# One group of eight units of keys instead of two of four in the softmax sums of each pair's second chunk of queries

## The edit

Chunk 1 has eight units of keys, 0 to 7: 0 to 4 with all 512 queries, 5, 6 and 7 with the last 384, 256 and 128. Before, they made two groups: 0 to 3 over 512 queries, and 4 to 7 over the last 384 queries, with the first 128 queries of unit 4 summed directly. Now one group holds all eight over 512 queries: unit 4 is added to the running sum like 1, 2 and 3, then 5, 6 and 7 to their parts of it, and nothing is summed directly. The groups are given in a table; those of chunks 0, 2 and 3 in it are the groups that the loop before made.

```diff
+ADDED_UP = (((0, 1, 2, 3),),
+            ((0, 1, 2, 3, 4, 5, 6, 7),),
+            ((0, 1, 2, 3), (4, 5), (6,), (7, 8), (9, 10, 11)),
+            ((0, 1, 2, 3), (4, 5, 6), (7,), (8, 9), (10, 11, 12)))
+
+
 def sum_groups(c):
-    units = key_units(c)
-    spans = [((lo - c * (TG // BLK)) * BLK, (lo - c * (TG // BLK) + n) * BLK) for _, lo, n, _, _ in units]
-    groups, i = [], 0
-    while i < len(units):
-        members, direct = [i], []
-        start, end = spans[i]
-        adds = []
-        while len(members) < GROUP and i + 1 < len(units):
-            a, b = max(start, spans[i + 1][0]), min(end, spans[i + 1][1])
-            if b - a < 2 * BLK:
-                break
-            if len(members) == 1:
-                direct += [(i, start, a - start), (i, b, end - b)]
+    spans = [((lo - c * (TG // BLK)) * BLK, (lo - c * (TG // BLK) + n) * BLK) for _, lo, n, _, _ in key_units(c)]
+    groups = []
+    for members in ADDED_UP[c]:
+        start, end = spans[members[0]]
+        adds, direct = [], []
+        for i in members[1:]:
+            a, b = max(start, spans[i][0]), min(end, spans[i][1])
+            if not adds:
+                direct += [(members[0], start, a - start), (members[0], b, end - b)]
                 start, end = a, b
-            i += 1
-            members.append(i)
             adds.append((i, a, b - a))
             direct += [(i, spans[i][0], a - spans[i][0]), (i, b, spans[i][1] - b)]
         if not adds:
-            direct = [(i, start, end - start)]
-        direct = [d for d in direct if d[2] > 0]
-        groups.append((tuple(members), (start, end - start) if adds else None, adds, direct))
-        i += 1
+            direct = [(members[0], start, end - start)]
+        groups.append((members, (start, end - start) if adds else None, adds, [d for d in direct if d[2] > 0]))
     return groups
```

## The computation

```python
# B, S, D = 2, 2048, 1024; 32 query heads of 32, 8 key/value heads
bmask = (kb <= qb) & ((qb - kb < 16) | ((kb + 1) % 8 == 0))     # blocks of 64
scores = jnp.einsum('bqhd,bkhd->bhqk', q, k) * SM_SCALE
scores = jnp.where(mask[None, None], scores, jnp.finfo(scores.dtype).min)
probs = jax.nn.softmax(scores, axis=-1)
ctx = jnp.einsum('bhqk,bkhd->bqhd', probs, v)
...
x = x + s * g          # s: attention's output, g: silu of the feed-forward part
```

## The kernel as it stood

| | kernel before |
|---|---|
| median of 3 runs | 2933.45 us |
| profiled execution, its time | 2933.94 us |
| profiled execution, its span | 2932.1 us |
| busy over the span | PE 95%, DVE 75%, Pool 58%, ACT 51% |
| stretch 900 to 1100 us (attention): busy of 200 us | PE 194.68, Pool 167.14, DVE 154.51, ACT 132.12 |
| the same stretch: granted TensorE clock | 0.97 |
| stretch 1111 to 1132 us (chunk 2 of one pair): busy of 21 us | PE 20.72, Pool 20.92, DVE 17.63, ACT 13.17 |
| waits, 900 to 1680 us: PE and its weight loads for `added` | 6.6 us in 8 waits, 13.0 us in 24 |

### Profiler output for the unedited kernel

How to read it: one execution, slowest core, us unless ns; L and a number is a source line. 1 busy time by engine, 2 the same in 40 slices (tenths; PEclk the granted TensorE clock), 3 DMA queues, 4 the chain that set the end, 5 groups by cost and what they waited for, 6 DMA issues and landing times. The chain is left out here.

```text
span 2932.1 us, 63900 instructions
## 1 busy us (share of the span) xinstructions
PE 2779.2 (95%) x19905; PEld 1254.7 (43%) x19905; DVE 2212.4 (75%) x4844; ACT 1501.7 (51%) x3241; POOL 1712.5 (58%) x698
## 2 busy tenths in 40 slices
PE   6999999949999999999999999999999699999999
PEld 3555555514444434434444444344344244444444
DVE  6878778768878778868778787788687677657875
ACT  3333333215766666666667666666666333333332
POOL 1333333316878978878978788789788222222222
PEclk9999999969999999999999999999999799999999
DMA  8444443334211220222022102202220333365565
GB/s 271 159 148 145 148 146 119 101 70 140 43 27 26 43 47 6 46 44 43 13 44 43 32 21 47 44 14 39 44 43 13 105 119 113 117 226 211 212 218 178
DMA packets 142846, 268.79 MB, mean 92 GB/s; under 512 B 17249, under 2 KB 58337, under 8 KB 140578
## 3 DMA queue, kind: packets, MB, share of 16 engines
q1 hardware_dynamic: 119458, 214.10, 26.7%
q10 hardware_dynamic: 23040, 50.34, 4.7%
HBM read 155.06 MB, written 109.05 MB: 90 GB/s over the span
## 5 line engine op out<-in xcount | busy, mean ns | idle before, releaser
L1314 ACT ACTIVATE probs<-bank 128x512 f32<-128x512 f32 (+6 forms) x2368 | 990.5, 489 | 515.7 <-PE bank L1476 508.4
L1271 POOL TENSOR_TENSOR added<-probs 128x2048 f32<-128x2048 f32 (+3 forms) x176 | 607.2, 3454 | 233.6 <-ACT probs L1314 225.9
L1476 PE MATMUL bank<-q_stack,k_stack 97*128 97x512 f16 (+6 forms) x2368 | 696.5, 330 | 27.5 <-issue 20.8
L1363 DVE TENSOR_REDUCE partial<-bank 128x1 f32<-128x512 f32 (+2 forms) x923 | 575.7, 663 | 182.7 <-PE bank L1455 182.0
L1358 DVE CUSTOM_DVE_ANT_0 bank<-bank,mask_wide 128x512 f32<-128x512 f32 (+3 forms) x1064 | 601.6, 612 | 127.0 <-PE bank L1455 123.5
L1455 PE MATMUL bank<-k_stack,q_stack 96*128 96x512 f16 (+4 forms) x2633 | 641.4, 317 | 37.1 <-DMA v_slot<-v_parts 34.0
L1275 POOL TENSOR_TENSOR added<-added,probs 128x2048 f32<-128x2048 f32 (+2 forms) x208 | 664.8, 3196 | 12.5
L2058 PE MATMUL bank<-w_first,mats 128*128 128x512 f16 x2304 | 511.7, 381 | 21.9 <-DVE mats L1912 17.5
L1487 PE MATMUL bank<-probs,v_slot 128*32 128x512 f32 (+6 forms) x4736 | 487.7, 491 | 2.9 <-ACT probs L1314 2.9
L1773 POOL TENSOR_TENSOR result<-tile,shared 128x512 f32<-128x512 f32 x128 | 166.8, 1310 | 474.3 <-DVE tile L1923 235.2
L729 POOL TENSOR_TENSOR rotated<-by_cos,by_sin 128x512 f32<-128x512 f32 x80 | 138.5, 1731 | 412.6 <-DVE by_sin L979 412.6
(11 more groups left out here) (159 smaller groups left out, 3116.6 us busy)
## 6 DMA issues: line engine op xcount, KB each, us to landing
q_stack<-q_parts SPq DMA_DIRECT2D x102, 256.0 KB, 9.0
xin<-x ACTq DMA_DIRECT2D x32, 512.0 KB, 7.3
ctx_parts<-scaled SPq DMA_DIRECT2D x64, 256.0 KB, 2.4
quarters<-ctx_parts SPq DMA_DIRECT2D x32, 512.0 KB, 3.9
dense_parts<-result ACTq DMA_DIRECT2D x64, 256.0 KB, 2.9
quarters<-xt_parts SPq DMA_DIRECT2D x32, 512.0 KB, 6.2
shared<-dense_parts SPq DMA_DIRECT2D x32, 512.0 KB, 5.2
shared<-x SPq DMA_DIRECT2D x32, 512.0 KB, 6.6
```

The source lines that it names most:

```text
L1271: nc.gpsimd.tensor_tensor(dst, of(members[0]), of(m), ALU.add).then_inc(units_added, 1)
L1314: nc.scalar.activation(probs[PROB_SLOT[unit]][:, h, 0:BLK * n], SCOREB[SCORE_SLOT[k]][:, 0:BLK * n], ACT.Exp, scale=SM_SCALE).then_inc(pro ...
L1363: nc.vector.tensor_reduce(dst, src, AX.X, ALU.max).then_inc(max_read, 1)
L1476: last = nc.tensor.matmul(o, a, b, start=(m == 0), stop=(m == len(mms) - 1), skip_group_check=True)
```

## Forecast, written ahead of the run

The prediction took TensorE to bound attention: 2933.4 us less 13.8 us of sums gave 2919.6, with Pool's addition off the path; a little given back made 2921 us, range 2911 to 2938.

## Measured

The edit cost 3.1% of the run time.

The changed kernel took 3025.37 us (median of 4 runs, 3022.24 to 3027.43) beside 2934.84 us for the kernel before in the same series: a ratio of 1.0306, 95% interval 1.029 to 1.0323. It is 3% slower, about 91 us, where 12 us faster was forecast.

The account below looks back on a forecast made before the run.

Parts of the forecast that it names:

- What leaves is the second group's sums, 0.86 us for each pair: Chunk 1 on TensorE: dropping the second group's sums saves 0.86 us per pair, 13.8 us over 16 pairs.
- One addition of 4.55 us on Pool for each pair, 73 us in all: Pool gains one 128x2048 addition per pair, 73 us more, but off the path if Pool's gaps take it.
- The buffer of unit 4 has about one microsecond to spare: Chunk 2's addition of units 4 and 5 ends near 1134.8; chunk 3's first exponentials want the buffer at 1136.01.
- the strongest way to a slower time: Without the spare microsecond, scores wait 2.3 us for Pool per pair, 37 us: about 2957 us; slower had chance 0.14.
- The new order may add or save a turn between kinds of matmul, so I give back a little: TensorE's re-planned order may change turns between matmul kinds here and there; the forecast went from 2919.6 to 2921 us.
- what leaves TensorE leaves the time: Attention: TensorE, busy 194.68 of 200 us, is the bound, so work removed shortens the time unless something new makes it wait.

## Looking back

### Why the prediction was wrong

**The main cause.** The added work itself did what was forecast, but the order of the whole attention stage is planned anew from the groups. Because Pool is one 4.55 us addition later in chunk 1, the plan puts chunk 2's sums of units 4 and 5 one run of products later, directly ahead of the sums of units 9 to 11. Those two groups share one of two buffers `added`. Pool can't start on 9 to 11 until TensorE has summed 4 and 5, and TensorE then has nothing in its order but the sums of 9 to 11. In each of the 16 pairs TensorE stands still for 3.19 us, and its granted clock falls at or behind the gap in 15 of them (in one pair 0.79 over the following 16 us, against 1.00 in the 17 us that end with the gap). Two runs show that this is it: with a third buffer for the last group, and Pool's work and every order unchanged, the changed kernel took 2940.7 us instead of 3025.4; and the kernel before, which keeps its two groups of four, with only its sums of 4 to 8 moved directly ahead of those of 9 to 11, took 3023.7 us instead of 2935.1.

**"What leaves is the second group's sums, 0.86 us for each pair": right in size.** With the group of eight in the order of the kernel before, TensorE spent 1.67 us less on sums in a turn of two pairs (22.63 to 20.96), against 1.72 forecast. That this leaves the time as well was shown by no run.

**"One addition of 4.55 us on Pool for each pair, 73 us in all": right in size.** Pool's busy time rose from 1712.5 to 1785.1 us. As mere load it isn't the cause of the 91 us: with a third buffer Pool had the same load, and the kernel took 0.18% more than the one before. That it is wholly off the path isn't shown. That kernel has 13 us less of sums and is still 5.7 us over, so the load and the new order together may cost up to 19 us.

**"The buffer of unit 4 has about one microsecond to spare", with the loss there as the strongest way to a slower time: not what happened.** The microsecond was used up: in the changed kernel ScalarE started these exponentials right as Pool ended the addition, but it had waited only 0.36 us there, and 2.0 us in all in 780 us of attention. (With the group of eight, its sums ordered by hand and a third buffer, it waited 6.1 us in 780, four times 1.5.) I had looked at the ring of eight `probs` and not at the ring of two `added`, where the same 4.55 us bite. The trace of the kernel before had shown Pool waiting for TensorE's sums already (3.9 us in 4 times from 900 to 1680 us, in chunk 3), and this was the sign to follow.

**"The new order may add or save a turn between kinds of matmul, so I give back a little": the step that failed.** I priced a re-planned order at 1.4 us, as if its places stayed and only their number changed. The plan works in steps: a sum is put into a run of products that begins after Pool is expected to be done, and the next such run can be some microseconds away. Here the run with unit 11's products began at 1158.3 and Pool was done with units 4 and 5 near 1159.7; their sum moved to 1163.45. The function's own times, which it goes by, show the same when it is run by itself for both kernels. It expects Pool to be done with 4 and 5 at 57.2 us of the turn before and at 61.7 after; the new order has unit 11's products at 61.0, where the old one had them at 66.5, and the sum goes to 66.0, behind the next products. And its estimate of Pool doesn't see the ring in such a case: it takes the buffer's release from the sums that are already placed, and when the additions of units 9 to 11 are planned, the sums of 4 and 5 aren't. So it starts these additions at 63.5 us, though by its own order the buffer is free only behind the sum that ends at 66.9. For a whole turn it plans 197.0 us before and 197.1 after, so even the plan had no gain of 1.7 us in it; this could have been read before the launch. A mended planner wasn't tried.

**How the loss is made up, as far as the traces tell.** The profiled executions differ by 93.5 us. TensorE's waits for Pool rose from 13.3 to 70.3 us, 57 us more: sixteen gaps of 3.19 us, and 0.75 us more at the end of each of the eight turns of the loop. Its clock stood at the lower of its two levels for 172.5 us of the trace before and for 242.0 us of the trace after; as full-speed time that is up to 35 us more. The sums gave back about 13 us. This makes 79 of the 93.5. TensorE also waits 0.7 us for VectorE in a turn, where it hadn't, which is 5.6 us in eight; four more turns between kinds of matmul in each turn of the loop are among what is left. The Trainium skill, page "TensorE: Matmul & The Clock Gate", section "HAM oscillation — how this bites in real kernels", reckons the price of a slow clock as the throttled time times 1 − 1.2/2.4. By that rule, an estimate, the 69.5 us more at the lower level cost 35 us, which is the same reckoning as above and no second measurement. TensorE's busy time fits it in size: it grew by 27.6 us although the sums were some 13 us shorter, so the other work took about 41 us longer, of which the clock would be 35.

**What stays open.** The third buffer leaves 5.7 us over the kernel before, although the sums are shorter. And in the order of the kernel before, with the sums moved, the group of eight took 2966.7 us, with a gap of 1.24 to 1.41 us in each pair in front of a sum placed too early; with that mended and a third buffer it took 2948.9 us, over 2940 us, as it would if Pool's additional work always cost more than the sums save. There the trace shows both ScalarE waiting for Pool's later additions, four times 1.5 us in 780 us, and TensorE held up more around the maxima that it makes for VectorE (53.8 us of a turn against 50.6); which of them takes the gain isn't isolated. So no order was found in which the 13 us reach the end, and it isn't shown that there is one. My premise that what leaves TensorE leaves the time was too simple: TensorE is busy 195 of 200 us, and still its time hangs on where in its order the work for the other engines stands.

### What to carry to other kernels

Where a fixed order is planned from the very thing that you change, compare the two orders before you price the change: look for work that slips past its place, and for two users of the same buffer that come to stand back to back. Where a planner gives its own times, look first whether the gain is in them. A ring of two buffers between two engines whose orders are both fixed needs other work on each side between the release and the next use; here a small extra buffer took away 85 of 91 us. A gap on TensorE costs more than its length when the granted clock falls behind it.

### What the runs showed of the hardware

Gaps of 3.19 us on TensorE stood in each of the 16 pairs of two kernels, the changed one and the one before with only the sums misplaced. In both, the granted clock fell at or behind the gap in 15 of the 16 (0.79 to 0.90 over the next 16 us), and once it stayed at 1.00. A part of that time was spent at the lower of the two levels (1.2 GHz), where a matmul of 97x512 took 0.63 instead of 0.38 us. Sixteen gaps of 1.24 to 1.41 us, in the group of eight with its sums ordered by hand, left it at 1.00 over the next 16 us. But the length of one gap doesn't decide it alone: in the kernel before, the clock fell at the end of every turn of the loop, where a gap of 1.44 us is followed some 4 us later by one of 2.5 to 3.4 us, and in four of the first seven turns it had fallen before this second gap began (0.68 over the 16 us from 1066.7 on). What sets these places apart wasn't tried.

What a stall costs with this can be read from the kernel before with only the sums misplaced, which does no other work than before. Its two gaps of 3.19 us in each of eight turns are 51 us. Its clock stood at the lower level for 251.5 us instead of 172.5, which is up to 40 us of full-speed time more. Together they are 91 us, and the profiled executions differ by 93.7 (2932.1 to 3025.8 us): the slow clock cost about four fifths of what the gaps themselves did.
